# Layer norms in the attention's own block, a joined last mixture of experts, and joined root-mean-square steps in a four-layer cross-attention kernel

**Trace summary.** How to read it: one execution, slowest core, us unless ns; L and a number is a source line. 1 busy time by engine, 2 the same in 40 slices (tenths; PEclk the granted TensorE clock), 3 DMA queues, 4 the chain that set the end, 5 groups by cost and what they waited for, 6 DMA issues and landing times. The chain is left out here.

```text
span 1680.4 us, 20143 instructions
## 1 busy us (share of the span) xinstructions
PE 1382.7 (82%) x7047; PEld 613.7 (37%) x7047; DVE 853.4 (51%) x1451; ACT 667.3 (40%) x1172; POOL 483.0 (29%) x466
## 2 busy tenths in 40 slices
PE   5779577639956699999999999999569866867997
PEld 2224212237953233333333333333247622233433
DVE  3768466372324656656665665663534345214343
ACT  3354414402224255545554554554324342342111
POOL 1013101134620144544453445444147600100000
PEclk9889869759987899999999999999879977788999
DMA  8400400319621000000000000000411130010000
GB/s 236 183 1 1 116 1 1 134 58 338 240 89 58 1 1 1 1 1 1 1 1 1 1 1 0 1 0 1 134 26 52 46 82 0 1 62 0 0 0 25
DMA packets 40043, 79.66 MB, mean 47 GB/s; under 512 B 7102, under 2 KB 26686, under 8 KB 38942
## 3 DMA queue, kind: packets, MB, share of 16 engines
q1 hardware_dynamic: 29068, 65.95, 11.6%
q0 software_dynamic: 4544, 9.32, 2.0%
q10 hardware_dynamic: 6336, 3.15, 0.7%
HBM read 70.60 MB, written 10.94 MB: 49 GB/s over the span
## 5 line engine op out<-in xcount | busy, mean ns | idle before, releaser
L2174 ACT ACTIVATE a_prob<-a_TP 128x512 f32<-128x512 f32 x256 | 138.9, 595 | 188.1 <-PE a_TP L1997 187.9
L2271 DVE TENSOR_REDUCE a_lat<-a_SP 128x2 f32<-128x1024 f32 x128 | 156.0, 1219 | 52.5 <-PE a_SP L1966 52.5
L1993 PE MATMUL a_TP<-a_qn,a_kn 64*128 64x512 f32 x512 | 148.9, 645 | 3.0 <-ACT a_prob L2174 3.0
L2386 POOL TENSOR_TENSOR a_acc<-a_prob 128x512 f32<-128x512 f32 x64 | 79.6, 1265 | 160.1 <-ACT a_prob L2174 160.1
L2008 PE MATMUL a_O<-a_prob,a_V 128*64 128x512 f32 x512 | 122.6, 599 | 0.2 <-ACT a_prob L2174 0.2
L2765 DVE TENSOR_REDUCE a_nm<-a_A 128x8 bf16<-128x616 f32 x96 | 76.5, 797 | 76.8 <-PE a_A L2545 76.5
L2930 POOL TENSOR_TENSOR a_on<-a_osb,a_rden 128x512 f32<-128x512 f32 x9 | 11.4, 1269 | 257.9 <-ACT a_osb L2694 257.9
L2395 POOL TENSOR_TENSOR a_acc<-a_acc,a_prob 128x512 f32<-128x512 f32 x64 | 79.6, 1265 | 13.5 <-ACT a_prob L2174 13.5
L2390 POOL TENSOR_TENSOR a_acc<-a_acc,a_prob 77x512 f32<-77x512 f32 x64 | 80.1, 1270 | 0.0
L2174 ACT ACTIVATE a_prob<-a_TP,a_rowneg 77x512 f32<-77x512 f32 x64 | 40.2, 677 | 97.2 <-PE a_TP L1997 97.2
L1993 PEld LDWEIGHTS a_TP<-a_qn,a_kn 64*128 64x128 f32 x512 | 41.0, 185 | 103.6 <-issue 75.4
(11 more groups left out here) (477 smaller groups left out, 2904.0 us busy)
## 6 DMA issues: line engine op xcount, KB each, us to landing
ring_w<-in_F_w SPq DMA_DIRECT2D x64, 512.0 KB, 8.1
f_yg<-expert_rows SPq DMA_DIRECT2D x16, 256.0 KB, 4.5
a_maskT<-in_maskT SPq DMA_DIRECT2D x1, 2304.0 KB
a_biasT<-in_biasT SPq DMA_DIRECT2D x1, 2304.0 KB
f_b<-in_F_b SPq DMA_DIRECT2D x1, 2048.0 KB
token_rows<-f_xtok ACTq DMA_DIRECT2D x8, 256.0 KB, 5.5
a_biasQ<-in_biasQ SPq DMA_DIRECT2D x1, 1848.0 KB, 7.6
f_W<-in_F_w SPq DMA_DIRECT2D x1, 1536.0 KB
```

The costliest lines, as they stand in the source:

```text
L1993: nc.tensor.matmul(TP[0:n, h, :], keys(h), qn[half(h), r % 4, :], start=True, stop=False)
L2174: nc.scalar.activation(prob[0:n, 2 * k + h, :], TP[0:n, h, :], ACT.Exp, bias=rowneg[0:n, b:b + 1] if k == 0 else 0.0).then_inc(p_ready, 1)
L2271: nc.vector.tensor_reduce(lat[:, g % 2, 2 * u:2 * u + 2], SP[:, :, :], AX.X, ALU.max, negate=True).then_inc(s_used, 1)
L2386: nc.gpsimd.tensor_tensor(acc[:, h, :], prob[:, 2 + h, :], prob[:, 4 + h, :], ALU.add).then_inc(added, 1)
```

**Starting point.**

| stretch, us | stage | TensorE busy, us | VectorE busy, us | granted clock |
|---|---|---|---|---|
| 11.8 to 60 | a0: norm, head, first batches | 35.1 | 23.5 | 0.79 |
| 185 to 230 | a1: norm, head, first batches | 28.4 | 18.8 | 0.73 |
| 319 to 370 | f1: norm, router, lists | 28.9 | 36.4 | 0.63 |
| 492 to 517.6 | f1: gather and sum | 4.5 | 11.9 | 0.50 |
| 1358 to 1384 | a3: norm and head | 19.9 | 12.6 | 0.84 |

**Task.**

```python
x = x + tanh(g_xattn[0]) * attention16(_layernorm(x), ctx, mask)          # stage a0
x = x + tanh(g_ffn[0])   * ternary_ffn(_layernorm(x))                     # f0
x = x + tanh(g_xattn[1]) * attention16_bias(_layernorm(x), ctx, keymask)  # a1
x = x + tanh(g_ffn[1])   * capacity_moe(_layernorm(x))                    # f1, 64 experts, top 3
x = x + tanh(g_xattn[2]) * latent_attention(ctx, _layernorm(x), mask)     # a2, 16 heads of 64
x = x + tanh(g_ffn[2])   * glu_moe(_layernorm(x))                         # f2, 8 experts, top 2
x = x + tanh(g_xattn[3]) * attention16_rope(_layernorm(x), ctx)           # a3
x = x + tanh(g_ffn[3])   * shared_moe(_layernorm(x))                      # f3, 16 experts, top 2, and a shared one

# shared_moe
gates = softmax(xt @ Wg.T); scores, inds = top_k(gates, 2); scores /= scores.sum(-1)
y = sum over the 2 of scores * down(silu(gate(xt)) * up(xt))
y = y + sigmoid(xt @ Wsg.T) * (silu(xt @ Ws_gate.T) * (xt @ Ws_up.T) @ Ws_down.T)
```

**Patch.**

- The 16-head attentions (a0, a1, a3) do the layer norm in their own block. Keys are made while the norm runs, queries follow batch by batch, and the maxima of the first batch alternate between two pairs of banks. Without rotary angles ScalarE writes the bf16 queries itself.
- In a2 the mean squares of queries and keys of a round are made together, by four products of 64 by 64 into two neighbouring banks, and are clipped, logged and raised as one piece of 1024. The keys' squares are stored with the halves swapped. Their banks are those of the values and the denominators.
- In f1 the token lists are made from bf16 operands, a group of tokens and a place in it apart, and the gather and the weighted sum of the experts' rows join the block before; the gather uses two queues and the ring's buffers.
- f3 is one block: norm, router, weights and units. The softmax over two experts is a tanh of half their difference, the weights are split in three bf16 parts for the spreading product, its weights are loaded in a3, and each batch is stored once it is updated.

```diff
 # latent_attention (a2)
-        O, DEN, QP, KP = (ps(n, [P, S]) for n in ("O", "DEN", "QP", "KP"))
+        MS = ps("MS", [P, 2, S])
+        DEN, O = MS[:, 0, :], MS[:, 1, :]
+        QP, KP = (ps(n, [P, S]) for n in ("QP", "KP"))
...
-                def mean_q(g):
-                    pe.wait_ge(q_squared, g + 1)
-                    nc.tensor.matmul(DEN[:, :], blk[:, :], sq[:, 0, :], start=True, stop=True).then_inc(qs_ready, 1)
-
-                def mean_k(g, bank=None):
-                    pe.wait_ge(k_squared, g + 1)
-                    nc.tensor.matmul((DEN if bank is None else bank)[:, :], blk[:, :], sq[:, 1, :], start=True,
-                                     stop=True).then_inc(ks_ready, 1)
+                def means(g):
+                    pe.wait_ge(q_squared, g + 1)
+                    pe.wait_ge(k_squared, 2 * g + 2)
+                    for h in range(2):
+                        nc.tensor.matmul(MS[half(h), 0, :], ones64[half(h), :], sq[half(h), 0, :], start=True,
+                                         stop=True)
+                        mm = nc.tensor.matmul(MS[half(1 - h), 1, :], ones64[half(h), :], sq[half(h), 1, :],
+                                              start=True, stop=True)
+                    mm.then_inc(ms_ready, 1)
...
                             if r + 3 < R:
                                 if r:
                                     pe.wait_ge(den_log, r)
-                                mean_q(r + 3)
+                                    pe.wait_ge(o_normed, r)
+                                means(r + 3)
                             if p == 0 and b:
+                                if r + 3 < R:
+                                    pe.wait_ge(ms_clipped, r + 4)
                                 output(b - 1, O, range(NP))
                         if s == 3:
                             if p == 0 and b:
                                 pe.wait_ge(x_updated, b)
+                            elif r + 3 < R:
+                                pe.wait_ge(ms_clipped, r + 4)
                             for k in range(3):
                                 values(r, k)
...
-                            if r + 3 < R:
-                                pe.wait_ge(negm_ready, r + 2)
-                                mean_k(r + 3)
...
+                def square_k(g):
+                    act.wait_ge(k_ready, g + 1)
+                    for h in range(2):
+                        nc.scalar.activation(sq[half(1 - h), 1, :], KP[half(h), :], ACT.Square).then_inc(k_squared, 1)
+
+                def rms(g):
+                    act.wait_ge(ms_clipped, g + 1)
+                    nc.scalar.activation(lnn[:, :, :], clip[:, :, :], ACT.Ln).then_inc(ms_log, 1)
...
+                    nc.vector.tensor_scalar(clip[:, :, :], MS[:, :, :], 1.0 / HD, 1e-16, ALU.mult,
+                                            ALU.max).then_inc(ms_clipped, 1)
 # quad_attention (a0, a1, a3)
-        norm_x(c, name + "_n", start_loads, prob)
-        TP, A = ps("TP", [P, QUAD, 512]), ps("A", [P, 2, 512])
-        O, DEN = ps("O", [P, 512]), ps("DEN", [P, 512])
+        TP, A, OD = ps("TP", [P, QUAD, 512]), ps("A", [P, 2, 512]), ps("OD", [P, 2, 512])
...
+                    bank = OD if b == 0 and half else A
...
+                for b in range(B - 1):
+                    centre(b)
+                pe.wait_ge(k_in, nfirst)
+                nc.tensor.matmul(A[:, 0, 0:KV], Wk[:, :], ctxall, start=True, stop=True).then_inc(k_ready, 1)
...
+                pe.wait_ge(loaded, nload)
+                queries(0)
+                variance(2)
+                queries(1)
+                variance(3)
 # capacity_moe (f1)
-                lw = tmp("lw", [P, 2, K, QT, CAP])
+                place_hot = tmp("place_hot", [P, 2, K, QT, CAP], BF16)
+                val = tmp("val", [P, B, K, QT, 2, E], BF16)
...
-                                        mm = nc.tensor.matmul(LIST[CAP * h:CAP * h + CAP, :], lw[:, b % 2, k, q, :],
-                                                              hot[:, b, k, q, h:E:2], start=at == (0, 0, 0),
+                                        mm = nc.tensor.matmul(LIST[CAP * h:CAP * h + CAP, :],
+                                                              place_hot[:, b % 2, k, q, :],
+                                                              val[:, b, k, q, :, h:E:2], start=at == (0, 0, 0),
...
+            def gather(queue, part):
+                for i in range(part, B * K, 2):
+                    b, k = divmod(i, K)
+                    queue.dma_start(gathered(b, k), c.yrows[k * T + b * S:k * T + (b + 1) * S, :]
+                                    .rearrange("(q p) d -> p q d", p=P)).then_inc(fetched[b], 16)
 # shared_moe (f3)
-        norm_x(c, name + "_n", start_loads)
-        top, place = route(c, ctx, router)
-        wt = expert_weights(c, ctx, name + "r", E, top, place, True)
+        GU = ps("GU", [P, 4, S])
+        BP, Y = ps("BP", [P, 2, S]), ps("Y", [P, 2, S])
...
+                for n in range(N):
+                    b, u = divmod(n, U)
+                    if n < 2:
+                        pe.wait_ge(normed, 2 * n + 2)
+                    else:
+                        pe.wait_ge(silued, n - 1)
+                    nc.tensor.matmul(GU[:, 2 * (n % 2), :], Wg[:, u, :], c.xn[:, tokens(b)], start=True,
+                                     stop=True).then_inc(g_ready, 1)
+                    if n >= 2:
+                        pe.wait_ge(up_mult, n - 1)
+                    nc.tensor.matmul(GU[:, 2 * (n % 2) + 1, :], Wu[:, u, :], c.xn[:, tokens(b)], start=True,
+                                     stop=True).then_inc(u_ready, 1)
+                    if n == 0:
+                        turn(0)
+                    if n >= 2:
+                        down(n - 2)
+                    if u < NE:
...
+                        nc.tensor.matmul(BP[:, n % 2, :], pairb[:, u, :], wT[:, b, :], start=True,
+                                         stop=True).then_inc(bp_ready, 1)
...
+                    if b + 1 < B and u == 2:
+                        route(b + 1)
+                    if b + 1 < B and u == 7:
+                        turn(b + 1)
 # flamingo_kernel
-        quad_attention(c, "a3", 3, "L3_Wq", "L3_Wk", "L3_Wv", wo="L3_Wo", rope=True)
-        shared_moe(c, "f3", 7)
+        shared = SharedWeights(c, ctx)
+        quad_attention(c, "a3", 3, "L3_Wq", "L3_Wk", "L3_Wv", wo="L3_Wo", rope=True, more_loads=shared.load)
+        shared_moe(c, "f3", 7, shared, out)
```

More of the change, by code:

```diff
@@ L1131, in _, with __init__, sb, load @@
                                                  scale=gk[:, 0, t:t + 1]).then_inc(scaled, 1)
[L1134 to L1139, removed]
+class SharedWeights:
+    def __init__(self, c, ctx):
+        self.c = c
+        def sb(n, shape):
+            return ctx.enter_context(c.nc.sbuf_tensor(f"f3_{n}", shape, F32))
+        self.gate, self.up, self.down = (sb(n, [P, 10, P]) for n in ("Wg", "Wu", "Wd"))
+        self.router, self.shared = sb("Wr", [P, 16]), sb("wsg", [P, P])
+        self.pair = sb("pair", [48, 8, P])
+        self.loaded = c.sem("f3_loaded")
+    def load(self, sp):
+        d = self.c.dram
+        for dst, src in ((self.gate[:, :, :], "F3_Wg"), (self.up[:, :, :], "F3_Wu"), (self.down[:, :, :], "F3_Wd"),
+                         (self.router[:, :], "F3_router"), (self.shared[:, :], "F3_Wsg")):
+            sp.dma_start(dst, d[src]).then_inc(self.loaded, 16)
+        for i in range(3):
+            sp.dma_start(self.pair[16 * i:16 * i + 16, :, :], d["pair"][0:16, :, :]).then_inc(self.loaded, 16)
+def shared_moe(c, name, gate, weights, out):
+    nc = c.nc
+    E, U, NE = 16, 10, 8
+    N = B * U
+    RING = 3
     with ExitStack() as ctx, c.phase():
-        router = Router(c, ctx, name + "r", E, "F3_router")
         def sb(n, shape, dt=F32):
@@ L1150, in sem @@
             return c.sem(f"{name}_{n}")
[L1152 to L1165, removed]
@@ L1167, in shared_moe @@
-        norm_x(c, name + "_n", start_loads)
-        top, place = route(c, ctx, router)
-        wt = expert_weights(c, ctx, name + "r", E, top, place, True)
-        GP, UP, BP = (ps(n, [P, 2, S]) for n in ("GP", "UP", "BP"))
-        YP = ps("YP", [P, S])
-        with nc.Block() as block:
+        Wg, Wu, Wd, wr, wsg, pair = (weights.gate, weights.up, weights.down, weights.router, weights.shared,
+                                     weights.pair)
+        sq, lnv, rstd = (sb(n, [P, 2, S]) for n in ("sq", "lnv", "rstd"))
@@ new lines, in shared_moe @@
+        s = sb("s", [P, QT, E])
+        top, place = sb("top", [P, QT, 8]), sb("place", [P, QT, 8])
+        pl = sb("pl", [P, QT, 8], U32)
+        dif, th, wk = sb("dif", [P, QT]), sb("th", [P, QT]), sb("wk", [P, 2, QT])
+        hot = sb("hot", [P, 2, QT, E])
+        wt, left = sb("wt", [P, QT, E]), sb("left", [P, 2, QT, E])
+        parts = sb("parts", [P, QT, 3 * E], BF16)
+        wT = sb("wT", [3 * E, B, S], BF16)
```

(130 more changed lines are left out.)

633 lines of the change are left out of this document (379 added, 254 removed).

**After the run.** Faster: a run takes 5.0% less time than it did.

The changed kernel took 1594.32 us (four runs, 1593.75 to 1603.72) beside 1681.64 us of the kernel before: a ratio of 0.9503, with a 95% interval of 0.9466 to 0.9540, or 5% less. The forecast was 1578 us, within 1548 to 1612. The direction and the range held; several terms of the sum did not.

A forecast was written before the change was run, and what follows sets the result against it. Stage savings add unless a later wait absorbs them; TensorE limits the last mixture's units and the latent attention. Last mixture -52, latent attention -19, three attention heads -20, capacity stage -10: -101, so 1578 us, between 1548 and 1612.

The forecast's parts named there:

- The head of the last stage: Last mixture of experts: merging the blocks starts the units at about 1508 instead of 1532 us, -23 us.
- Batch seams and output: Last mixture of experts: batch seams and the output in four parts, together -8 us.
- The spreading product: Last mixture's units: two f32 passes spreading the weights become one bf16 pass, 32 times 0.65 us, -21 us.
- The latent attention: Stage a2, TensorE throughout: four 64 by 64 mean products replace two full ones in 29 rounds; -19 us after the clip's cost.
- four quarter products share the array: Latent attention's mean products: if the four share the array, 0.75 us goes in each of 29 rounds, -22 us.
- the joint clip holds two banks longer: Latent attention: the joint clip holds O and DEN longer and may cost 0.1 us a round, turning -22 into -19.
- The rotary attention: Head of a3, last of three 16-head attentions: loses a barrier and makes keys before queries, estimated -8 us.
- The bias attention: Head of a1, second of three 16-head attentions: loses a barrier and makes keys before queries, estimated -7 us.
- The mask attention: Head of a0, first of three 16-head attentions: same change, but it waits for its mask; estimated -5 us.
- The capacity mixture: Capacity stage f1: lists with half the passes -3 us, joined gather and sum -7 us.
- The way to slower: Latent attention: quarters run serially, +1.7 us, and clip stalls TensorE 2 us, +107 against -82, 1704 us; slower 0.02.

**Why the forecast held in sum and missed in its terms.**

The main cause of the 5% is the last mixture of experts: from 190.4 to 149.0 us, and with the new last stage put alone into the kernel before, the kernel took 1635.93 us instead of 1675.66. Then come the bias attention (-19.0 us) and the capacity mixture (-16.1). The forecast was 1578 us, and the time went from 1681.64 to 1594.32. That it came within some 16 us is in part luck: three stages gave 32 us less than forecast (the last mixture 11, the latent attention 13, the rotary attention 8), and three gave 20 us more (the bias attention 12, the capacity mixture 6, an unchanged mixture 2).

- **The head of the last stage** was forecast at -23 us from merging norm, router and weights into the units' block. Right: the first unit's spreading product comes 18.35 us after the stage's start, where the units began after 41.8 us before, -23.4 (the first two products of unit 0, 1.7 us, are done before it). Batch seams and output were put at -8; what is left beside the units went from 18.3 to about 9 us, also right.
- **The spreading product** was sized at -21 us, taking a bf16 product of 0.21 us in place of an f32 one. This term was 10 us too large, the one step of the last stage that failed. A unit went from 3.43 to 3.09 us, -10.9 over 32 units. The product covers 48 rows between products of 128, and that change costs 0.3 us a unit: with f32 operands over 48 rows the unit took 3.82 us, although the same count of f32 products over 128 rows takes 3.43 (so 0.4 us there); with bf16 operands padded to 128 rows it took 2.79, which is what the forecast had. The gate of the shared expert moving from the head into the units, +3.4 us, was left out of the sum as well.
- **The latent attention** was forecast at -19 us and gave -5.9. That four quarter products share the array was right: the mean squares took 1.02 us instead of 2.01, and with no wait the round gets 0.90 us shorter, more than the 0.75 of the forecast. The step that the joint clip holds two banks longer and costs 0.1 us a round was wrong in cause and size: 0.33 us went because the key norm moved in front of a reduction that TensorE waits for. So a round fell by 0.56 us, from 18.00 to 17.44; with that one step moved back it was 17.10. The forecast had 0.65 us in each of 29 rounds, which is not far off; the larger miss is what it did not price. Only 25 rounds are such rounds. The three rounds at batch borders went from 24.87 to 26.00 us (+3.4 in all), and the run-up to the first rounds, where nothing hides the chain of clip, log and power, got 7.1 us longer. Rounds -14.0, borders +3.4, run-up +7.1 and the first and last rounds -2.4 make the -5.9. With full products for the joined mean squares a round took 18.84 us, more than before the change: joining without the quarters was a loss. That the longer chain causes the 7.1 us is read from the traces and was not tried alone: TensorE's two waits for normalised queries there grew from 1.55 to about 3.1 us each, the product behind the second one took 2.07 us instead of 1.1, and the granted clock of the run-up fell from 0.88 to 0.78. What lengthened the border rounds was not looked into by a run.
- **The rotary attention** was forecast at -8 us because its head loses a barrier and makes the keys before the queries. It gave +0.4, and that hides a longer head: the first scores came 3.4 us later than before (52.8 us after the stage's start instead of 49.4), and the loop behind, with the same products, took 3 us less at a higher granted clock (0.84 instead of 0.81). The step that failed is that making the keys first saves time here. Keys need five loads and a spread of their own: the first batch was normalised only after them, and the query products of batch 2 stood ahead of the mean square of batch 0. With the first batch normalised ahead of the keys and its mean square ahead of those products, the head took 38.9 us.
- **The bias attention** was put at -7 and gave -19.0, of which 16.9 lie ahead of its first scores. The step that failed was using one estimate for all three heads. About half of it lies ahead of the first maximum, which came 17.0 us after the stage's start instead of 25.6: before, the keys stood on VectorE behind a wait of 5.62 us for a small product that TensorE issued after all value products. The other half is the eight maxima, 9.5 us instead of 17.8, since each took 2.2 us with one pair of banks and a granted clock of 0.73. With the maxima in one pair of banks again they took 13.9 us, so the second pair is worth 4.4 us. The order, the missing barrier and the clock make up the other 12 or so and were not separated. Other traces show the stage with the new code at up to 120.5 us and with the old at 135.4, so the gain is known only as 13 to 21 us.
- **The mask attention** was put at -5 and its stage gave -4.0, with the first scores 4.1 us earlier. Right, within a spread of 4 us between traces of this code (165.3 to 169.6 us for the stage).
- **The capacity mixture** was put at -10 and gave -16.1: its head of norm, router and lists became 6.9 us shorter (forecast 3) and its joined gather and sum 9.2 us (forecast 7). Neither was tried alone.
- **The way to slower** (1704 us) assumed that the quarter products run one after another, 1.7 us more a round, and that TensorE then waits 2 us more for both banks. They do not: the four start within 0.02 us of each other, and the wait that came in a usual round was 0.33 us.

**What to carry to other kernels.**

A short product between full ones should use the same number of rows as its neighbours: padding 48 rows to 128 with zeros saved 9 us in 32 units. Joining two small chains into one saves instructions, but whoever waits for the half that was ready first may then wait longer, so read the waits of TensorE after it and put the reductions it needs ahead of the rest. "The same change" in three instances of a function has three prices, since each head is held by another engine or load.

**What was not expected of the hardware.**

Going from products over 128 rows to one over 48 and back cost 0.3 us with bf16 operands (a unit of 3.09 us instead of 2.79) and 0.4 us with f32 (3.82 instead of 3.43), while going from f32 to bf16 over 128 rows cost nothing that shows (0.22 us for the bf16 product, 0.86 for the f32 one behind it).

Identical code of the rotary attention's loop took 74.7, 79.0 and 87.2 us in three kernels of this study, with TensorE's granted clock at 0.91, 0.85 and 0.73. The stretches, from the kernel with the key norm moved, from the changed kernel, and from the one with the spreading product issued twice:

```profile
1356.60:1431.30 74.70, 52.85 (x405) 15.37 (x404) 22.28 (x30) 32.71 (x39) 7.62 (x6) 0.91 0.00 1
```

```profile
1364.00:1443.00 79.00, 57.54 (x406) 15.67 (x404) 22.33 (x31) 32.71 (x39) 7.62 (x6) 0.85 0.00 1
```

```profile
1363.80:1451.00 87.20, 65.53 (x406) 17.49 (x405) 22.33 (x31) 32.83 (x40) 7.60 (x6) 0.73 0.00 1
```

VectorE's and ScalarE's busy times are the same in all three, within 0.2 us. The bias attention did the same on a smaller scale (114.8 to 120.5 us with unchanged code). So a difference of under 10 us in the whole time is better read from the stage that was changed than from the total, and a gain in one stage can be partly lost in the next: the shorter head of the rotary attention was followed by a slower loop.
